# A pre-norm decoder layer on one core: cross-attention's q and k parts prepared at earlier steps, the keys' turn in another PSUM bank

## The edit

For cross-attention's items the turn, the split, the writes and the read back get lags of their own: the keys' turn (u = 0) goes from -22 to -28, the queries' (u = 1) from -18 to -23, the writes from -16, -14, -13 to -21, -18, -17, the reads from -11, -10 to -15, -14. The keys' turn of these items writes bank 7 (`MB`) instead of bank 4, and the waits for the banks change with it. A few small stages (variance of the cross norm, five of the router's) move by one step. Self-attention's items keep their lags.

```diff
--- before.py
+++ after.py
@@ -305,17 +305,22 @@
         def ctx_count(b):
             return 16 * (b // 2 + 1)
 
-        RAW_AT, HI_AT, REST_AT, MID_AT, LO_AT = (-22, -18), (-21, -17), (-20, -16), (-18, -15), (-17, -14)
+        RAW_AT, HI_AT, REST_AT, MID_AT, LO_AT = (
+            ((-22, -18), (-28, -23)), ((-21, -17), (-27, -22)), ((-20, -16), (-26, -21)), ((-18, -15), (-25, -19)),
+            ((-17, -14), (-23, -18)))
 
         def split_at(n, lags):
 
             for u in range(2):
-                i = at(n, lags[u], 0, ITEMS)
+                i = prepared(n, (lags[0][u], lags[1][u]))
                 if i is not None:
                     yield i, u
 
-        WRITE_AT, READ_AT = (-16, -14, -13), (-11, -10)
-        STATS, AGGR, ROOT, NORM = (-54, -42), (-51, -41), (-47, -39), (-43, -32)
+        def raw_bank(i, u):
+            return MB if i >= B and u == 0 else XB
+
+        WRITE_AT, READ_AT = ((-16, -14, -13), (-21, -18, -17)), ((-11, -10), (-15, -14))
+        STATS, AGGR, ROOT, NORM = (-54, -43), (-51, -41), (-47, -39), (-43, -32)
         XN_TURN = -41
         MASKS = -4
         Z_AT, EZ_AT, ELU_AT = (-32, -28), (-30, -26), (-29, -25)
@@ -328,7 +333,7 @@
         MAX_SPLIT, MAX_TURN, MAX_COPY = HALF_H, HALF_H + 2, HALF_H + 3
         SUM_COPY, SUM_TURN, SUM_OUT = (SUM + 6, SUM + 14), (SUM + 7, SUM + 16), (SUM + 8, SUM + 18)
         R_STATS, R_AGGR, R_ROOT, R_NORM, R_TURN, R_COPY, R_LOGITS, R_MAX, R_EXP, R_GATES, R_CHOSEN, R_WEIGHTS, R_RANK, R_FITS, R_VALUES, R_INDEX = (
-            ADDED + d for d in (1, 2, 3, 9, 11, 12, 15, 16, 17, 20, 22, 24, 25, 26, 27, 28))
+            ADDED + d for d in (1, 3, 4, 9, 12, 13, 15, 16, 18, 20, 22, 24, 25, 26, 27, 28))
 
         def prepared(n, lags):
 
@@ -441,9 +446,9 @@
                 for n in range(-LEAD, END):
                     if got := unit(n, MAX_COPY, HALF_H, 2):
                         put_rows(*got)
-                    for i, side in once(n, READ_AT, 0, ITEMS):
+                    for i, side in (*once(n, READ_AT[0], 0, B), *once(n, READ_AT[1], B, ITEMS)):
                         read_parts(i, side)
-                    for i, p in once(n, WRITE_AT, 0, ITEMS):
+                    for i, p in (*once(n, WRITE_AT[0], 0, B), *once(n, WRITE_AT[1], B, ITEMS)):
                         write_part(i, p)
                     if (i := at(n, VALUES + 2, B, ITEMS - 2)) is not None:
                         load_ctx(i - B + 2)
@@ -498,10 +503,15 @@
                     else:
                         eng.wait_ge(ctx_normed, 2 * (i - B) + 2)
                     reach(eng, rest_made, 2 * i + u)
-                    if u == 0:
+                    if i >= B and u == 0:
+                        eng.wait_ge(v_copied, B)
+                        eng.wait_ge(sum_used, 2 * (i - 4) + 1)
+                        if i - 6 >= B:
+                            RD.wait(eng, "slot", i - 6 - B)
+                    else:
                         reach(eng, sum_used, 2 * (i - 4) + 2)
                     for j in range(4):
-                        ins = pe.transpose(XB[:, j * P:(j + 1) * P], raw_block(i, u, j), ident[:])
+                        ins = pe.transpose(raw_bank(i, u)[:, j * P:(j + 1) * P], raw_block(i, u, j), ident[:])
                     ins.then_inc(turned, 1)
 
                 def score_again(i, h):
@@ -536,6 +546,8 @@
                         eng.wait_ge(v_copied, min(i + 3, B - 1) + 1)
                         if i - 2 >= B:
                             RA.wait(eng, "exp1", i - 2 - B)
+                        if i + 3 >= B:
+                            eng.wait_ge(rest_made, 2 * min(i + 3, ITEMS - 1) + 1)
                     else:
                         eng.wait_ge(rest_made, 2 * min(i + 3, ITEMS - 1) + 2)
                     for tt in range(T):
@@ -629,6 +641,7 @@
                         eng.wait_ge(sum_used, 2 * min(i + 1, ITEMS - 1) + 1)
                         if b:
                             RD.wait(eng, "slot", b - 1)
+                        eng.wait_ge(rest_made, 2 * min(i + 5, ITEMS - 1) + 1)
                         for tt in range(T):
                             for k in range(K2):
                                 ins = pe.matmul(MB[:, tt * E:(tt + 1) * E], x3T[b % 2][:, k, tt * P:(tt + 1) * P],
@@ -661,7 +674,7 @@
                     eng.wait_ge(turned, 2 * i + u + 1)
                     if u == 0:
                         reach(eng, stk_st[(i - 1) % 2], 48 * ((i - 1) // 2 + 1))
-                    a.activation(part_of(i, u, 0), XB[:].rearrange("p (j n) -> p j n", n=P), ACT.Copy).then_inc(hi_made, 1)
+                    a.activation(part_of(i, u, 0), raw_bank(i, u)[:].rearrange("p (j n) -> p j n", n=P), ACT.Copy).then_inc(hi_made, 1)
 
                 def split_mid(i, u):
                     eng.wait_ge(rest_made, 2 * i + u + 1)
@@ -919,8 +932,8 @@
                     for i, u in split_at(n, REST_AT):
                         eng.wait_ge(hi_made, 2 * i + u + 1)
                         reach(eng, lo_made, 2 * (i - 1) + u + 1)
-                        v.tensor_tensor(rem_of(u), XB[:].rearrange("p (j n) -> p j n", n=P), part_of(i, u, 0), ALU.subtract)\
-                            .then_inc(rest_made, 1)
+                        v.tensor_tensor(rem_of(u), raw_bank(i, u)[:].rearrange("p (j n) -> p j n", n=P), part_of(i, u, 0),
+                                        ALU.subtract).then_inc(rest_made, 1)
                     for i, tap in once(n, LEP_TAPS, 0, B):
                         side, k = divmod(tap, K2)
                         if side == 0:
```

## The computation

```python
# x (16,256,256), ctx (16,256,512), itok (16,1): 16 heads of 16
x = x + self_attention(layernorm(x))                  # elu+1, rope, softmax, depthwise conv of v
x = x + cross_attention(ctx, layernorm(x), b, itok)   # below
x = x + moe(layernorm(x))                             # 64 experts, top 8, capacity 160, one shared

def cross_attention(memory, query, b, seq_len):
    Q = split_heads(query) * dh ** -0.5
    Kh, Vh = split_heads(memory[:, :, :256]), split_heads(memory[:, :, 256:])
    logits = einsum('bhqd,bhkd->bhqk', Q, Kh) + b + MASK_VALUE * (1 - valid)
    return merge_heads(einsum('bhqk,bhkd->bhqd', softmax(logits), Vh))
```

## Baseline

| what | before |
|---|---|
| median of 3 executions | 1695.31 us (1693.59 to 1705.36) |
| the profiled execution | 1689.8 us, its span 1688.0 us |
| PE busy | 1534.6 us, 91% of the span |
| DVE busy | 855.7 us, 51% |
| ACT busy | 731.8 us, 43% |
| POOL busy | 891.2 us, 53% |

### One profiled run, no edit

The page is one execution under the profiler, slowest core; times in us unless marked ns, Lnnn a source line. Parts: engine busy times, 40 slices in busy tenths (PEclk is TensorE's granted clock), DMA queues, the critical chain, the costliest instruction groups (busy, mean ns, idle before and its releaser), DMA issues. The chain is left out here.

```text
span 1688.0 us, 33537 instructions
## 1 busy us (share of the span) xinstructions
PE 1534.6 (91%) x11794; PEld 1236.0 (73%) x11794; DVE 855.7 (51%) x1935; ACT 731.8 (43%) x1467; POOL 891.2 (53%) x1191
## 2 busy tenths in 40 slices
PE   4799999998888888848999969999999999999997
PEld 2456666654544445427888859999999999999997
DVE  4799999988987889845443301111111111111111
ACT  3478777787876778733333211111111111111111
POOL 5666666642365667667777524444444444444443
PEclk9899999999998899979999979999999999999999
DMA  6333333347666767322210047777777777777774
GB/s 200 116 109 109 114 108 115 115 127 221 178 142 154 161 170 181 97 79 70 51 50 26 26 146 256 259 258 258 257 257 255 241 253 256 253 254 254 255 249 138
DMA packets 107985, 287.66 MB, mean 170 GB/s; under 512 B 28356, under 2 KB 84868, under 8 KB 93412
## 3 DMA queue, kind: packets, MB, share of 16 engines
q1 hardware_dynamic: 81252, 262.51, 47.4%
q0 software_dynamic: 26624, 23.76, 8.4%
HBM read 234.90 MB, written 49.82 MB: 169 GB/s over the span
## 5 line engine op out<-in xcount | busy, mean ns | idle before, releaser
L809 DVE TENSOR_REDUCE nm<-bank 128x2 f32<-128x512 f32 x512 | 346.8, 684 | 65.1 <-PE bank L475 64.1
L1327 POOL DMA_INDIRECT out<-yse,idx x128 | 184.8, 1444 | 362.0 <-DVE yse L1430 323.8
L1439 DVE TENSOR_TENSOR gTe<-bank,sge 128x480 f32<-128x480 f32 x128 | 84.2, 658 | 569.8 <-ACT sge L1415 569.8
L657 ACT ACTIVATE ex<-bank 128x512 f32<-128x512 f32 x512 | 300.5, 596 | 122.8 <-PE bank L512 121.3
L475 PE MATMUL bank<-kT,qT 99*128 99x256 bf16 x1024 | 204.5, 282 | 52.7 <-DMA kT<-biasT 38.9
L1415 ACT ACTIVATE sge<-bank 128x480 f32<-128x480 f32 x128 | 73.0, 570 | 388.9 <-PE bank L1370 388.9
L1370 PE MATMUL bank<-xgT,ew 128*128 128x160 f32 x1536 | 222.8, 302 | 6.6 <-DMA ew<-in_ew 5.6
L475 PEld LDWEIGHTS bank<-kT,qT 99*128 99x128 bf16 x1024 | 78.3, 100 | 197.0 <-issue 84.3
L1370 PE MATMUL bank<-xgT,arena 128*128 128x160 f32 x1536 | 219.3, 299 | 1.4 <-DMA arena<-in_ew 1.4
L1370 PEld LDWEIGHTS bank<-xgT,ew 128*128 128x128 f32 x1536 | 212.8, 192 | 10.2 <-issue 9.3
L1370 PEld LDWEIGHTS bank<-xgT,arena 128*128 128x128 f32 x1536 | 211.2, 190 | 1.6 <-issue 1.6
(11 more groups left out here) (164 smaller groups left out, 2187.9 us busy)
## 6 DMA issues: line engine op xcount, KB each, us to landing
ew<-in_ew SPq DMA_DIRECT2D x32, 2304.0 KB, 8.5
arena<-in_ew SPq DMA_DIRECT2D x32, 2304.0 KB, 8.4
stk<-stg SPq DMA_DIRECT2D x96, 256.0 KB
qT<-stk SPq DMA_DIRECT2D x96, 256.0 KB
kT<-stk SPq DMA_DIRECT2D x96, 256.0 KB
cx<-in_ctx SPq DMA_DIRECT2D x16, 512.0 KB, 5.3
rows<-row SPq DMA_DIRECT2D x16, 320.0 KB
xt_dram<-xnT SPq DMA_DIRECT2D x16, 256.0 KB
```

The lines of the kernel that those rows point to most:

```text
L657: a.activation(ex[:, h % (2 * G), :], bank[2 + h % 2][:], ACT.Exp, scale=float(D) ** -0.5)\
L809: v.tensor_reduce(nm[:, :, h], bank[h % 2][:].rearrange("p (t n) -> p t n", t=T), AX, ALU.max, negate=True).then_inc(max_found, 1)
L1327: pl.indirect_dma_start(out=y, out_offset=bass.IndirectOffsetOnAxis(ap=idx[k][:, c:c + 1].bitcast(U32), axis=0), in_=yse[par][:, c, :], in ...
L1439: v.tensor_tensor(gTe[par][:, half * HALF:(half + 1) * HALF], bank[2 * half][:, 0:HALF], sge[half][:], ALU.mult).then_inc(e_gated, 1)
```

## A guess before measuring

DVE's 34.8 us of idle time behind PE was taken as the bound; less 4.5 us of late reads and 3 us of new waits, 27 us remained: 1695.3 - 27 = 1668 us, 8 times in 10 between 1656 and 1684 us.

## Timing with the edit

Slower: a run takes 4.7% more time than it did.

| what | before | after |
|---|---|---|
| median of 4 executions | 1696.82 us (1693.59 to 1705.36) | 1775.43 us (1773.05 to 1777.26) |
| ratio of the times | | 1.0468, 95% interval 1.0436 to 1.0500 |
| span of the profiled execution | 1688.0 us | 1772.7 us |
| PE busy | 1534.6 us, 91% | 1551.3 us, 88% |
| DVE busy | 855.7 us, 51% | 851.4 us, 48% |

The difference, 81.0 us, is there in full when the last item of cross-attention is through `score`, and behind it the stages nearly keep their lengths (the shared expert starts 81.1 us later, the span ends 84.7 us later).

The account below looks back on a forecast made before the run.

Parts of the forecast that it names:

- The wait to be removed: Cross-attention, line 475: PE's fifteen waits for the read back of q and k, 37.8 us together, would nearly all go.
- the term for new waits: Cross-attention's turns: keys wait for the router's rank work, queries for the turned sums; short new waits estimated at 3 us.
- The clock: PE in cross-attention: steadier work should keep its clock nearer 1.00 than 0.90, adding little with DVE as the limit.
- DVE as the limit of the gain: Cross-attention: DVE, already busy 46.87 of 50 us at best, bounds the gain by its 34.8 us idle behind PE.
- gave 7.5 us of it back: Cross-attention: taken off the 34.8 us, 4.5 us for reads that stay late and 3 us for new short waits.
- The strongest way to the slower side: Cross-attention's turns: stalls of about 1.3 us twice in 16 items, 42 us against 34.8 us; slower by over 1%: 0.06.

## Looking back

### Why the prediction was wrong

- **Main cause.** The changed kernel is slower, 1775.43 against 1696.82 us, because the reads of q and k, moved four steps forward, are now issued by SyncE just ahead of a small transfer that PE needs soon: the negated maxima of heads 8 to 15, three DMAs of 4 KB for each item. PE's wait for them grew from 4.2 to 97.2 us. With the reads alone put back behind that transfer (one step earlier than before the change), all else of the change kept, the wait is 2.4 us and the kernel takes 1681.73 us, 0.9943 (0.9919 to 0.9967) of the 1690.51 us that the kernel before took beside it.
- **The wait to be removed: right.** The prediction said that PE's wait for the read back of q and k, 37.8 us, would nearly go. It went entirely.
- **The step that failed** is the term for new waits: 3 us, for the banks alone. It rested on the statement that no work is added, that the bytes stay the same and that the transfer engines have room, which is true and not enough. It asked what the moved stages wait for, and not who comes behind them in the order of SyncE. In place of 3 us the runs showed 97.2 us of PE's waiting for the rows of maxima. An item takes 16 steps, and the rows of maxima have step 3; the reads moved from steps 5 and 6 to 1 and 2, across it. Seven reads take SyncE 4.6 us to issue, the router's two stores that follow 1 us more, and all of it starts only when the rows are being copied, as SyncE first stands about 4 us until the writes of the same q and k have landed. The rows, which used to leave as soon as they were ready, left 5.4 us late and then took 3.1 us longer to land. Between their copy and their use there are about 6.6 us; they took 12.0 instead of 3.5 us.
- **Doses agree.** The kernel before took 1690.51 us beside these runs. With only the router's two stores moved behind the rows PE waited 70.5 us for the rows and the kernel took 1743.55 us; with only the keys' reads behind them, 45.0 us and 1703.47 us. With the rows issued by ScalarE and all the reads left early PE waited 5.6 us for them and the kernel took 1709.60 us; there PE waited 42.5 us for ScalarE, which gave its time to issuing.
- **The clock.** The prediction had a steadier PE whose clock rises. With the new holes it was lower: from 400 us to the last first-pass logits it was 0.84 of full speed against 0.92. Of the 81 us lost there, 61 us are idle time and 20 us are a busier PE (285.3 us against 265.7 us); of these, by an estimate from the count of matmuls (2552 against 2480), some 12 us go with the clock and 8 us are more matmuls in the stretch. After the stall that ended at 626.7 us the granted clock was 0.59 of full speed up to 632.0 us, largely the lower level, 1.2 GHz.
- **DVE as the limit of the gain: seen, and under-sized.** The prediction took DVE's 34.8 us of idle time behind PE as the bound, gave 7.5 us of it back and expected 27 us. With the reads behind the rows, the wait for q and k fell by 25.6 us (37.8 to 12.2), but PE's wait for VectorE's maxima rose from 4.3 to 14.6 us and that for ScalarE's exponentials from 0.6 to 6.6 us, so the last first-pass logits came 9.5 us sooner (713.3 to 703.8 us). If the 12.2 us still waited there, where the reads are one step early and not four, had gone in full as well, that would be 21.7 us, less than the 27 us forecast; so it is likely, though no run shows it, that 1668 us was too low even without the collision. Whether those new short waits come from the turns' closer distance to VectorE or only from a pipeline with less slack was not tried.
- **The strongest way to the slower side**, stalls of the turns for banks, was not what happened: that sum gave 1702 us, and all of these waits were in the kernel that took 1681.73 us.

### What to carry to other kernels

When a transfer is moved in a loop of steps, write down the place modulo the loop of everything that the same engine issues, and look at what the move has jumped over: the cost falls on the next small, urgent transfer, not on the one that moved. Count the time of issuing (about 0.63 us for each DMA of a read here) as well as the bytes, and compare the sum with the time from the small transfer's source to its use. A change that gains in its own row of waits can be judged only with the rows of the other transfers on that engine beside it, even those with 4 us in them.

### What was new about the hardware here

- Issuing was not free for the issuer: three reads took SyncE 1.86 us, three rows of 4 KB about 2.0 us. With six more issues for each item ScalarE stood 55 us ahead of its copies of the sums, and PE waited 42.5 us for ScalarE's results, against 5.6 us for the rows.
- A transfer of 4 KB with no reads just ahead of it took 1.75 us from the start of its issue to its landing (the third of a set, median of the first half's rows in the changed kernel), and a set of three 3.1 us from the first issue. When 2.16 MB had been issued just ahead, a set of three took 6.2 us in the median and up to 11.2 us.
- A stall of 8.3 us on PE was followed by slower work: in the 5.3 us behind it PE was busy all the time at a granted clock of 0.59, and the first pair of `score_again`'s matmuls took 0.61 us, against 0.38 us for a pair of them ahead of the stall (616.95 us).
